# Cached keys stored with the head dimension first and loaded unturned, values fetched by indirect transfers from POOL

## The chip, the core and the metric

The kernel runs on one core of a Trainium2 chip. Time is device microseconds (us) of one execution, the median of several. Engines: PE multiplies matrices, ACT and DVE work on PSUM and SBUF, POOL on SBUF only, and SP issues transfers (DMA). Each engine runs its own instructions in order and meets the others at semaphores.

## The reference, cut to what matters

Two layers are added to x (8 sequences of 128 tokens, width 512). The second contains an attention over a paged cache, and that is where the change lies:

```
L = NPP * PSIZE                                   # 16 pages of 32 keys = 512
kc = k_cache[block_table].reshape(bsz, L, HK, D)  # 8 key heads, D = 128
vc = v_cache[block_table].reshape(bsz, L, HK, D)
k_all = jnp.concatenate([kc, k], axis=1)          # and 128 new keys: 640
v_all = jnp.concatenate([vc, v], axis=1)
scores = jnp.einsum('bqhd,bkhd->bhqk', q, k_all) * SCALE
scores = jnp.where(valid[:, None, None, :], scores, -1e+30)
probs = jax.nn.softmax(scores, axis=-1)
o = jnp.einsum('bhqk,bkhd->bqhd', probs, v_all)
return jnp.einsum('bse,de->bsd', o.reshape(bsz, seqlen, HQ * D), Wo)
```

Ahead of it stands an adapter layer, behind it a gated mixture of 64 small experts.

## The kernel before

Three blocks run one after the other, with a barrier of all engines between them: `layer0` (to 111 us), `attention` (to 1260 us) and `layer1_ffn`.

`attention` works in 64 units, one for each pair of key head (u // 8) and sequence (u % 8), with four query heads in each. float32 products are made of three products of float32r halves, so every operand is split into a `_hi` part (a rounding copy) and a `_lo` part (the rest). In unit u:

- PE (`unit`, L818) makes the scores of u, in between the projections of u+1 (`project_kv`, `project_q`), turns the exponentials block by block (`p_turn`, L807), adds the output projection of u-1 (`output`, L801), and multiplies by the values (`pv`, L814). Within that, `turn` (L766) turns what the scores of u+1 need: the four 128x128 blocks of cached keys into PSUM bank `b_y` (L772), the new keys (L775), and the four query heads (L778).
- ACT makes the exponentials (L885), then the `_hi` parts. `turned` (L865) is that of the keys and queries just turned.
- DVE masks the scores and finds each row's maximum (`biggest`, L969), after the second of these normalizes the output of u-1 (`out_norm`, L1006), and makes the `_lo` parts.
- POOL splits the weights of the next group (L1036, L1038) and the cached values of u+1 (`values`, L1054, L1056), adds the rotary terms, and makes `oT_lo` (L1060).
- SP issues every transfer (`unit`, L710). For unit u these are: the turned activations of u+2 (`xT`, L72), the page numbers of u+2 read into registers (L57), the 16 pages of keys and values of u+2 (`load_kv`, L66; a page's 32 rows of 1 KB hold keys and values side by side) in portions of 8, 4 and 4, then the mask of u+2 (L686) and a piece of weights (L690). Between the portions stand the two legs of a round trip: `rden`, the reciprocals of the softmax sums of u, goes to DRAM (L694), and comes back to every partition as `bc` (L700). The second waits until the first has landed. `out_norm` needs `bc`.

The kernel's order is written out by hand. There are two buffers for what is loaded, chosen by u % 2, but one for `kT_hi` and `kT_lo`. Loops run over pairs of units, with the first and the last units outside.

Of the kernel before, what the change touches and what calls it, by code (L numbers as in the profile page):

```python
# [5 lines left out]
ALU = mybir.AluOpType  # L6
# [48 lines left out]
def page_numbers(nc, keep, u):  # L55

    return nc.values_load_multi_w_load_instructions(  # L57
        keep["pages"][0:1, bass.ds((u % B) * NPP, NPP)], engines=(mybir.EngineType.SP,), min_val=0, max_val=63)[1]


def load_kv(nc, sp, t, keep, u, slot, numbers, j0, j1):

    for j in range(j0, j1):
        at = PAGE * (j % 4)
        src = t["kv"][bass.ds(u // B, 1), bass.ds(numbers[j], 1)]
        sp.dma_start(keep["kv"][at:at + PAGE, slot, j // 4].rearrange("p a d -> p (a d)"),  # L66
                     src.rearrange("g o k n -> (g o k) n")).then_inc(keep["s_kv"][slot], 16)
# [8 lines left out]
def layer0(nc, t, dram, keep):  # L76


    with ExitStack() as ctx:  # L79
# [21 lines left out]
        seq_ci = sb("seq_ci", [B, 1], I32)  # L101
        seq_c = sb("seq_c", [B, 1])
# [65 lines left out]
        s_ids = sem("l0_ids")  # L168
        s_base = sem("l0_base")
# [36 lines left out]
        def _(sp):  # L206
# [49 lines left out]
            sp.dma_start(keep["pages"][:, :], t["pages"].rearrange("(o b) p -> o (b p)", o=1)).then_inc(s_ids, 16)  # L256
            next_w(2, 0)
# [14 lines left out]
            load_kv(nc, sp, t, keep, 0, 0, page_numbers(nc, keep, 0), 0, NPP)  # L272
            next_x(B - 1, 1)
            load_kv(nc, sp, t, keep, 1, 1, page_numbers(nc, keep, 1), 0, NPP // 2)
# [7 lines left out]
        @block.gpsimd  # L282
        def _(pool):
            G = nc.gpsimd

            def split_adapter(n, slot):

                pool.wait_ge(s_bhi, 3 * n + 3)
                G.tensor_tensor(w_lo[slot][:, HK2:KT, :], w_raw[slot][:, HK2:KT], w_hi[slot][:, HK2:KT, :].bitcast(F32),
                                ALU.subtract).then_inc(s_bpl, 1)  # L290

            def step(n, slot):
                if n < B - 2:
# [15 lines left out]
            schedule(step)  # L309

# [279 lines left out]
def attention(nc, t, dram, keep):  # L590

    with ExitStack() as ctx:
# [12 lines left out]
        xT, kv = keep["xT"], keep["kv"]  # L605
# [39 lines left out]
        s_xT, s_kv = keep["s_xT"], keep["s_kv"]  # L645
# [9 lines left out]
        s_kcT = sem("s_kcT")  # L655
# [28 lines left out]
        def _(sp):  # L684
# [20 lines left out]
            load_kv(nc, sp, t, keep, 1, 1, page_numbers(nc, keep, 1), NPP // 2, NPP)  # L705
# [32 lines left out]
        def _(pe):  # L738
# [27 lines left out]
            def turn(u, par):  # L766

                pe.wait_ge(s_kv[par], (u // 2) * 16 * NPP + 16 * NPP)
                if not isinstance(u, int) or u > 0:
                    pe.wait_ge(s_ya, u)  # L770
# [23 lines left out]
            def output(u):  # L794

                at = ((u // B) % 2) * WCOLS + WQ + WKV
                pe.wait_ge(s_ol, u + 1)
# [20 lines left out]
            def unit(u, par, n):  # L818

                pe.wait_ge(s_qkl, 3 * u + 3)  # L820
# [32 lines left out]
        def _(act):  # L853
# [10 lines left out]

            def turned(u, par):  # L865
                act.wait_ge(s_kcT, u + 1)
                A.activation(kT_hi[:, 0:L], b_y[:, :], ACT.Copy).then_inc(s_kch, 1)
# [14 lines left out]
            def unit(u, par, n):  # L882
# [8 lines left out]
                for k in range(KTILES):  # L891
                    p_hi(u, k)
                if n != "last":
                    turned(u + 1, 1 - par)

            own(0, 0)
# [9 lines left out]
        def _(dve):  # L906
# [115 lines left out]
        def _(pool):  # L1022
# [29 lines left out]
            def values(u, par):  # L1052
                wait_alone(pool, s_tick_pool, (s_kv[par], (u // 2) * 16 * NPP + 16 * NPP))
                G.tensor_copy(v_hi[:, par, 0:LT], kv[:, par, :, 1]).then_inc(s_vc, 1)  # L1054
                pool.wait_ge(s_vc, u + 1)
                G.tensor_tensor(v_lo[:, par, 0:LT], kv[:, par, :, 1], v_hi[:, par, 0:LT].bitcast(F32), ALU.subtract).then_inc(s_vs, 1)  # L1056
# [5 lines left out]
            def unit(u, par, n):  # L1062
# [5 lines left out]

# [5 lines left out]
            add_q(0)  # L1074
            values(0, 0)
            unit(0, 0, "first")
            with pool.Fori(0, (UNITS - 2) // 2) as i:
                unit(2 * i + 1, 1, "body")
                unit(2 * i + 2, 0, "body")
            unit(LAST, 1, "last")  # L1080
# [261 lines left out]
def program(nc, t, out):  # L1342
# [6 lines left out]
    with ExitStack() as ctx:  # L1349
# [3 lines left out]
        def sem(name):  # L1353
# [6 lines left out]
            "pages": sb("pages", [1, B * NPP], I32),  # L1360
            "raw": raw,

            "kv": raw.rearrange("p k d -> p (k d)").rearrange("p (s t a d) -> p s t a d", s=2, t=LT, a=2),
# [9 lines left out]
            "s_kv": [sem("s_kv0"), sem("s_kv1")],  # L1373
# [62 lines left out]
```

## Time and profile before

| | us |
|---|---|
| median of 3 runs | 1329.78 (1328.03 to 1333.34) |
| the profiled execution | 1334.84, with a span of 1333.0 |
| PE busy | 1261.0 (95% of the span) |
| DVE busy | 922.0 (69%) |
| ACT busy | 690.6 (52%) |
| POOL busy | 580.6 (44%) |
| mean busy share of the DMA engines in attention | three to four tenths |

PE's clock is at its full level in almost the whole span (mean 0.983). Issuing a transfer isn't counted as busy, so the table says nothing of SP: its load has to be read from the timeline of its queue. In the rows further down, the first number of a timeline row is its start and the second its length, both in us. An entry in square brackets is idle time of the engine just before it, with what ended it.

### The profile page before, as it was taken

The numbers are of one execution on the slowest core, as the hardware profiler recorded it, in microseconds if no ns is written. First come the engines' busy times: TensorE is split into PE (matmuls) and PEld (weight loads), VectorE is DVE, ScalarE is ACT, GpSimd is POOL, SyncE is SP. The second block draws the span as 40 slices with busy tenths as digits, with TensorE's granted clock in tenths as the row PEclk, the third lists the DMA queues.
The fourth block names the chain that finished last, engine by engine and source line by source line (L and its number), as shares of the span: only waits on it lengthen the run. The fifth ranks groups of instructions, "written<-read, shape, count | busy, mean of one in ns | idle before, by whom it ended". The sixth has DMA issues, their size and how long they took to land. (4 is left out here: it accounts for less than half of the span.)

```text
span 1333.0 us, 32818 instructions
## 1 busy us (share of the span) xinstructions
PE 1261.0 (95%) x7416; PEld 1101.3 (83%) x7416; DVE 922.0 (69%) x2281; ACT 690.6 (52%) x1912; POOL 580.6 (44%) x616
## 2 busy tenths in 40 slices
PE   4886999999999999999999999999999999999798
PEld 3775888888888888888888888888888888888686
DVE  6873777776777777777777777677767777677365
ACT  5442555555555555555555555555555555555221
POOL 2542444444444444444444444444444444444100
PEclk9897999999999999999999999999999999999899
DMA  7753433334333433334334433333334333433111
GB/s 256 240 200 127 107 84 99 103 102 105 105 107 108 97 97 101 100 100 107 105 105 108 106 87 103 97 104 106 105 105 108 105 96 98 97 105 78 55 40 40
DMA packets 112794, 143.30 MB, mean 108 GB/s; under 512 B 31347, under 2 KB 77308, under 8 KB 112772
## 3 DMA queue, kind: packets, MB, share of 16 engines
q1 hardware_dynamic: 110468, 136.76, 36.9%
q10 hardware_dynamic: 2304, 6.29, 1.2%
q8 instruction: 9, 0.15, 0.0%
q14 instruction: 13, 0.11, 0.0%
HBM read 134.43 MB, written 8.53 MB: 107 GB/s over the span
## 5 line engine op out<-in xcount | busy, mean ns | idle before, releaser
L885 ACT ACTIVATE P<-P,nb,rstd 128x640 f32<-128x640 f32 x256 | 235.2, 920 | 337.8 <-DVE nb L975 330.6
L969 DVE CUSTOM_DVE_ANT_0 P<-bank,mask 128x640 f32<-128x640 f32 x256 | 210.7, 823 | 121.4 <-PE bank L790 111.7
L876 ACT ACTIVATE pT_hi<-bank 128x512 fp32r<-128x512 f32 x320 | 179.3, 612 | 158.4 <-PE bank L807 158.4
L1060 POOL TENSOR_TENSOR oT_lo<-oT,oT_hi 128x512 fp32r<-128x512 f32 x64 | 83.0, 1297 | 408.1 <-ACT oT_hi L880 408.1
L951 DVE TENSOR_TENSOR pT_lo<-bank,pT_hi 128x512 fp32r<-128x512 f32 x320 | 201.5, 675 | 1.3 <-ACT pT_hi L876 1.3
L807 PEld LDWEIGHTS bank<-ident,P 128*128 128x128 f32 x1280 | 146.4, 140 | 60.3 <-ACT P L885 43.0
L807 PE MATMUL bank<-ident,P 128*128 128x128 f32 x1280 | 174.4, 275 | 18.8 <-ACT P L885 18.3
L762 PE MATMUL b_q<-wg_hi,xT 128*128 (+1 forms) x512 | 139.0, 393 | 0.0
L814 PE MATMUL b_o<-pT_hi,v_hi 128*128 128x512 f32 x320 | 137.2, 429 | 1.6 <-DVE pT_lo L951 1.6
L814 PE MATMUL b_o<-pT_lo,v_hi 128*128 128x512 f32 x320 | 126.4, 395 | 0.0
L814 PE MATMUL b_o<-pT_hi,v_lo 128*128 128x512 f32 x320 | 126.1, 394 | 0.0
L790 PE MATMUL bank<-kT_hi,qT_hi 128*128 128x320 f32 x512 | 117.6, 311 | 2.0 <-DVE qT_lo L947 1.8
L790 PE MATMUL bank<-kT_hi,qT_lo 128*128 128x320 f32 x512 | 117.2, 310 | 0.0
L790 PE MATMUL bank<-kT_lo,qT_hi 128*128 128x320 f32 x512 | 117.1, 310 | 0.0
L918 DVE TENSOR_TENSOR rot_a<-b_q,rope 128x512 f32<-128x512 f32 x64 | 44.3, 692 | 100.5 <-ACT junk L863 100.5
L762 PEld LDWEIGHTS b_q<-wg_hi,xT 128*128 128x128 f32 x512 | 94.0, 189 | 15.9
L1038 POOL TENSOR_TENSOR wg_lo<-wg_raw,wg_hi 128x640 f32 (+1 forms) x63 | 98.3, 1560 | 15.6 <-POOL wg_hi L1036 15.6
L790 PEld LDWEIGHTS bank<-kT_hi,qT_hi 128*128 128x128 f32 x512 | 87.1, 190 | 8.3 <-DVE qT_lo L947 2.2
L1006 DVE TENSOR_TENSOR oT<-b_o,bc 128x512 f32<-128x512 f32 x64 | 69.2, 1082 | 35.0 <-DMA bc<-rden_dram 33.1
L1042 POOL TENSOR_TENSOR rs_a<-ss,c_mul 128x5 f32<-128x5 f32 x64 | 12.6, 198 | 172.5 <-ACT junk L863 172.5
L754 PE MATMUL b_kv<-wg_hi,xT 128*128 (+1 forms) x512 | 83.6, 286 | 3.5 <-PEq L79 3.5
L790 PEld LDWEIGHTS bank<-kT_hi,qT_lo 128*128 128x128 f32 x512 | 86.1, 189 | 0.0
(205 smaller groups left out, 2674.7 us busy)
## 6 DMA issues: line engine op xcount, KB each, us to landing
xT<-x1T_dram SPq DMA_DIRECT2D x64, 512.0 KB, 4.0
raw<-in_kv SPq DMA_DIRECT2D x1024, 32.0 KB, 1.8
wg_raw<-in_wg SPq DMA_DIRECT2D x71, 320.0 KB, 3.0
bc<-rden_dram SPq DMA_DIRECT2D x64, 256.0 KB, 3.3
mask<-mask_dram SPq DMA_DIRECT2D x64, 160.0 KB, 3.2
raw<-in_loraT SPq DMA_DIRECT2D x4, 1024.0 KB, 5.7
w_raw<-in_loraT SPq DMA_DIRECT2D x4, 1024.0 KB, 6.5
x1T_dram<-base_raw ACTq DMA_DIRECT2D x8, 512.0 KB, 3.1
```

Source lines behind the costliest of these rows:

```text
L754: mm = PE.matmul(b_kv[:, 0:2 * HD], xT[:, par, a, k], w[:, bass.ds(at + WQ + 2 * HD * k, 2 * HD)], start=(m == 0), stop=(m == len(terms3) ...
L762: mm = PE.matmul(b_q[:, :], xT[:, par, a, k], w[:, bass.ds(at + GQ * k, GQ)], start=(m == 0), stop=(m == len(terms3) - 1))
L790: mm = PE.matmul(out[:, 512 * half:512 * half + NKEY // 2], a[:, q], k[:, NKEY // 2 * half:NKEY // 2 * (half + 1)], start=(m == 0), stop=( ...
L807: mm = PE.transpose(bank[(k % 4) // 2][:, 512 * (k % 2) + 128 * h:512 * (k % 2) + 128 * h + 128], P[:, h, 128 * k:128 * k + 128], ident[:, :])
L814: mm = PE.matmul(b_o[:, :], v[:, par, k], p[:, k % NPT], start=(k == 0 and m == 0), stop=(k == KTILES - 1 and m == 2))
L876: A.activation(pT_hi[:, k % NPT], bank[(k % 4) // 2][:, 512 * (k % 2):512 * (k % 2) + 512], ACT.Copy).then_inc(s_pth, 1)
L885: A.activation(P[:, h], P[:, h], ACT.Exp, bias=nb[:, h:h + 1], scale=rstd[:, par, h:h + 1], accum_out=den[:, h:h + 1]).then_inc(s_ex, 1)
L951: V.tensor_tensor(pT_lo[:, k % NPT], bank[(k % 4) // 2][:, 512 * (k % 2):512 * (k % 2) + 512], pT_hi[:, k % NPT].bitcast(F32), ALU.subtrac ...
L969: V.tensor_tensor_reduce(out=halves(P[:, h]), in0=bank[h % 2][:, :].rearrange("p (t n) -> p t n", t=2)[:, :, 0:NKEY // 2], in1=halves(mask ...
L1006: V.tensor_tensor(oT[:, :].rearrange("p (h s) -> p h s", h=REP), b_o[:, :].rearrange("p (h s) -> p h s", h=REP), bc[:, :, :].rearrange("p ...
L1038: G.tensor_tensor(w_lo[:, bass.ds(at, CH)], w_raw[:, par], w_hi[:, bass.ds(at, CH)].bitcast(F32), ALU.subtract).then_inc(s_ws, 1)
L1060: G.tensor_tensor(oT_lo[:, :], oT[:, :], oT_hi[:, :].bitcast(F32), ALU.subtract).then_inc(s_ol, 1)
```

## The change

The keys lie in DRAM as [key head, page, head dimension, 32 keys], so a page arrives as 128 rows (one per partition) of 128 bytes and needs no turn. The values lie apart, with 512 bytes per key. SP issues 16 transfers for a unit's keys, all ahead of `rden`. POOL issues four indirect transfers for a unit's values, each of 128 rows whose numbers stand in SBUF. The numbers are made once, at the end of `layer0`, from two small new inputs. `kT_hi` of the cached keys is made by ACT between two copies of `p_hi`, and `kT_lo` by POOL instead of DVE, both from SBUF.

```diff
+def load_k(nc, sp, t, keep, u, slot):
+    numbers = nc.values_load_multi_w_load_instructions(
         keep["pages"][0:1, bass.ds((u % B) * NPP, NPP)], engines=(mybir.EngineType.SP,), min_val=0, max_val=63)[1]
-def load_kv(nc, sp, t, keep, u, slot, numbers, j0, j1):
-    for j in range(j0, j1):
-        at = PAGE * (j % 4)
-        src = t["kv"][bass.ds(u // B, 1), bass.ds(numbers[j], 1)]
-        sp.dma_start(keep["kv"][at:at + PAGE, slot, j // 4].rearrange("p a d -> p (a d)"),
+    for j in range(NPP):
+        src = t["kT"][bass.ds(u // B, 1), bass.ds(numbers[j], 1)]
+        sp.dma_start(keep["kT"][:, slot, PAGE * j:PAGE * j + PAGE], ...).then_inc(keep["s_k"][slot], 16)
+def load_v(nc, pool, t, keep, u, slot):
+    rows = t["v"].rearrange("g o k n -> (g o k) n")
+    nc.gpsimd.tensor_copy(keep["row_at"][slot][:, :], keep["rows"][:, bass.ds(u * LT, LT)]).then_inc(keep["s_row"], 1)
+    wait_alone(pool, keep["s_row_tick"], (keep["s_row"], u + 1))
+    for a in range(LT):
+        pool.indirect_dma_start(keep["v"][:, slot, a], None, rows,
+                                bass.IndirectOffsetOnAxis(ap=keep["row_at"][slot][:, a:a + 1], axis=0)).then_inc(keep["s_v"][slot], 16)
...
         (layer0, SP)
-            load_kv(nc, sp, t, keep, 1, 1, page_numbers(nc, keep, 1), 0, NPP // 2)
+            load_k(nc, sp, t, keep, 1, 1)
         (layer0, POOL, at its end: ten small operations that make the row numbers)
+            pool.wait_ge(s_blo, 2 * B - 2)
+            load_v(nc, pool, t, keep, 0, 0)
+            load_v(nc, pool, t, keep, 1, 1)
...
         (attention, SP)
-            load_kv(nc, sp, t, keep, 1, 1, page_numbers(nc, keep, 1), NPP // 2, NPP)
...
-                    wait_alone(sp, s_tick_sp, (s_kcT, u + 1), (s_vs, u + 1))
-                    numbers = page_numbers(nc, keep, u + 2)
-                    load_kv(nc, sp, t, keep, u + 2, par, numbers, 0, NPP // 2)
+                    wait_alone(sp, s_tick_sp, (s_kch, u + 1), (s_klo, u + 1))
+                    load_k(nc, sp, t, keep, u + 2, par)
                 rden_out(u, par)
                 if more:
                     load_mask(u + 2, par)
-                    load_kv(nc, sp, t, keep, u + 2, par, numbers, NPP // 2, 3 * NPP // 4)
                 rden_in(u, n == "first")
-                if more:
-                    load_kv(nc, sp, t, keep, u + 2, par, numbers, 3 * NPP // 4, NPP)
...
         (attention, PE: turn)
-                for k in range(LT):
-                    mm = PE.transpose(b_y[:, 128 * k:128 * k + 128], kv[:, par, k, 0], ident[:, :])
-                mm.then_inc(s_kcT, 1)
...
         (attention, ACT)
+            def cached_hi(u, par):
+                act.wait_ge(s_k[par], (u // 2) * 16 * NPP + 16 * NPP)
+                A.activation(kT_hi[:, 0:L], kT[:, par], ACT.Copy).then_inc(s_kch, 1)
                 for k in range(KTILES):
                     p_hi(u, k)
+                    if k == 1 and n != "last":
+                        cached_hi(u + 1, 1 - par)
...
         (attention, DVE: turned)
-                dve.wait_ge(s_kch, u + 1)
-                V.tensor_tensor(kT_lo[:, 0:L], b_y[:, :], kT_hi[:, 0:L].bitcast(F32), ALU.subtract).then_inc(s_qkl, 1)
...
         (attention, POOL)
+            def cached_lo(u, par):
+                pool.wait_ge(s_kch, u + 1)
+                G.tensor_tensor(kT_lo[:, 0:L], kT[:, par], kT_hi[:, 0:L].bitcast(F32), ALU.subtract).then_inc(s_klo, 1)
+            def unit(u, par, n, more=True):
+                if more:
+                    wait_alone(pool, s_tick_pool, (s_vs, u + 1))
+                    load_v(nc, pool, t, keep, u + 2, par)
```

On SP's queue, in the loop of `attention`, this stands between the last pages ahead of `rden` and the return of `bc`. Before:

```order
L66 ISA
L66 DMA raw<-in_kv 32x256
L694 DMA rden_dram<-rden 128x4
L686 ISA
L686 DMA mask<-mask_dram 128x640
L66 ISA
L66 DMA raw<-in_kv 32x256
...
L51 REGISTER_ALU x2
L700 DMA bc<-rden_dram 128x512
```

And now:

```order
L61 ISA
L61 DMA raw<-in_kT 128x32
L717 DMA rden_dram<-rden 128x4
L709 ISA
L709 DMA mask<-mask_dram 128x640
L51 REGISTER_ALU x2
L723 DMA bc<-rden_dram 128x512
```

The four page transfers between the two legs of the round trip, and four behind the second, have moved ahead of the first. Their number in a unit is 16 as before, and each now has 128 rows instead of 32.

On POOL's queue, in the same loop, from the start of a unit. Before:

```order
L1060 TENSOR_TENSOR oT_lo<-oT,oT_hi 128x512
L1041 ISA
L1042 TENSOR_TENSOR rs_a<-ss,c_mul 128x5
L1043 ISA
L1044 TENSOR_TENSOR rs_b<-rs_a,c_add 128x5
L1045 REGISTER_ALU
L1046 TENSOR_TENSOR rstd<-rs_b,c_pow 128x5
L1049 REGISTER_ALU
L1050 TENSOR_TENSOR rot_a<-rot_a,rot_b 128x512
```

And now:

```order
L67 COPY row_at1<-rows 128x4
L51 REGISTER_ALU
L70 DMA raw<-in_v,row_at1 128x128 x4
L1081 REGISTER_ALU
L1082 TENSOR_TENSOR oT_lo<-oT,oT_hi 128x512
...
L1068 TENSOR_TENSOR rot_a<-rot_a,rot_b 128x512
L1078 TENSOR_TENSOR kT_lo<-raw,kT_hi 128x512
```

A copy and four indirect transfers stand ahead of `oT_lo`, and `kT_lo` behind the rotary sum, ahead of the weights.

## Rows read from the trace of the kernel before

**Rows 1.** Waits of the whole span: who waited for whom, us, times, longest.
```profile
DVE oT L1006 <- DMA bc<-rden_dram: 33.1, 50, 1.3
PE bank L807 <- ACT P L885: 18.3, 34, 3.3
```

**Rows 2.** Timeline of SP's queue, one unit near the middle.
```profile
605.30 0.35 SPq L72 DMA_DIRECT2D xT<-x1T_dram  x1
611.34 4.30 SPq L66 DMA_DIRECT2D raw<-in_kv  x8
615.75 0.35 SPq L694 DMA_DIRECT2D rden_dram<-rden  x1
...
616.89 1.99 SPq L66 DMA_DIRECT2D raw<-in_kv  x4
619.22 0.35 SPq L700 DMA_DIRECT2D bc<-rden_dram  x1
...
622.79 0.35 SPq L72 DMA_DIRECT2D xT<-x1T_dram  x1
```

**Rows 3.** Waits of SP's queue for `rden`, whole span.
```profile
SPq L52 <- DVE rden L988: 21.7, 3, 14.6
```

**Rows 4.** Timeline of SP's queue: `xT` issued in unit 1, and in unit 61.
```profile
143.90 0.35 SPq L72 DMA_DIRECT2D xT<-x1T_dram  x1
```
```profile
1203.75 0.36 SPq L72 DMA_DIRECT2D xT<-x1T_dram  x1
```

**Rows 5.** Timeline of DVE, `out_norm` and the reciprocals: the same unit, then two late ones.
```profile
604.92 1.09 DVE L1006 TENSOR_TENSOR oT<-b_o,bc 128x512 f32<-128x512 f32 x1 [0.33 <-DMA bc<-rden_dram]
609.20 0.18 DVE L988 RECIPROCAL rden<-den 128x4 f32<-128x4 f32 x1 [1.08 <-ACT P L885]
...
1207.97 0.18 DVE L988 RECIPROCAL rden<-den 128x4 f32<-128x4 f32 x1 [1.08 <-ACT P L885]
...
1225.22 0.18 DVE L988 RECIPROCAL rden<-den 128x4 f32<-128x4 f32 x1 [1.08 <-ACT P L885]
```

**Rows 6.** Timeline of DVE: the first reciprocal of the attention.
```profile
136.01 0.18 DVE L988 RECIPROCAL rden<-den 128x4 f32<-128x4 f32 x1 [1.08 <-ACT P L885]
```

**Rows 7.** Timeline of PE: the turn of the cached keys, and what follows it.
```profile
614.94 0.60 PE L772 MATMUL b_y<-ident,raw 128*128 128x128 f32 x4
615.38 0.27 PE L775 MATMUL b_kv<-ident,krot_a 128*128 128x128 f32 x1
```

**Rows 8.** The last unit but one on SP's queue, with no pages to load.
```profile
1225.51 0.35 SPq L694 DMA_DIRECT2D rden_dram<-rden  x1
1227.43 0.35 SPq L700 DMA_DIRECT2D bc<-rden_dram  x1
```

**Rows 9.** Line L694: from issue of `rden` to its landing.
```profile
DMA to landing us min/median/max: 1.4/1.4/3.1
```

**Rows 10.** Durations of single issues (ns min/median/max): pages, `bc`; and one of 128 short rows, in layer0's timeline.
```profile
L66 SPq DMA_DIRECT2D raw<-in_kv x1024: 315/316/1452, 83.8 to 1218.7; - x171
```
```profile
L700 SPq DMA_DIRECT2D bc<-rden_dram x64: 320/350/350, 139.3 to 1244.0; - x64
```
```profile
1.55 0.42 SPq L225 DMA_DIRECT2D tok<-in_tok  x1
```

**Rows 11.** The page: packets of SP's transfers, MB, share of 16 engines' span.
```profile
q1 hardware_dynamic: 110468, 136.76, 36.9%
```

**Rows 12.** Timeline of POOL in the same unit, and PE's output projection.
```profile
607.03 1.30 POOL L1060 TENSOR_TENSOR oT_lo<-oT,oT_hi 128x512 fp32r<-128x512 f32 x1 [6.20 <-ACT oT_hi L880]
...
616.86 1.30 POOL L1056 TENSOR_TENSOR v_lo<-raw,v_hi 128x512 fp32r<-128x512 f32 x1
```
```profile
610.07 1.17 PE L801 MATMUL b_y<-wg_hi,oT_hi 128*128 x4
```

**Rows 13.** POOL's first work in the attention, and its idle time at the barrier.
```profile
111.68 3.52 POOL L1024 MEMSET yacc<- 128x4096 f32 x1 [7.27 <-POOLq L79]
```

More of the change, by code:

```diff
@@ L101, in layer0 @@
         seq_ci = sb("seq_ci", [B, 1], I32)
+        pages = sb("page_no", [128, B * LT], I32)
+        pages_f = sb("page_f", [128, B * LT])
+        row_in = sb("row_in", [128, 1])
         seq_c = sb("seq_c", [B, 1])
@@ L168, in layer0 @@
         s_ids = sem("l0_ids")
+        s_pages = sem("l0_pages")
+        s_rows = sem("l0_rows")
         s_base = sem("l0_base")
@@ L256, in _ @@
             sp.dma_start(keep["pages"][:, :], t["pages"].rearrange("(o b) p -> o (b p)", o=1)).then_inc(s_ids, 16)
+            for q in range(4):
+                sp.dma_start(pages[32 * q:32 * q + 32, :], t["pages_by_row"][q:q + 1, :].to_broadcast([32, B * LT])).then_inc(s_pages, 16)
+            sp.dma_start(row_in[:, :], t["row_in"]).then_inc(s_pages, 16)
             next_w(2, 0)
@@ L309, in _ @@
             schedule(step)
+            pool.wait_ge(s_pages, 80)
+            G.tensor_copy(pages_f[:, :], pages[:, :]).then_inc(s_rows, 1)
+            pool.wait_ge(s_rows, 1)
+            G.tensor_scalar(pages_f[:, :], pages_f[:, :], float(PAGE), row_in[:, 0:1], ALU.mult, ALU.add).then_inc(s_rows, 1)
+            pool.wait_ge(s_rows, 2)
+            for g in range(HK):
+                G.tensor_scalar(keep["rows"][:, B * LT * g:B * LT * (g + 1)], pages_f[:, :], float(64 * PAGE * g), None, ALU.add).then_inc(s_rows, 1)
+            pool.wait_ge(s_rows, 2 + HK)
+            pool.wait_ge(s_blo, 2 * B - 2)
+            load_v(nc, pool, t, keep, 0, 0)
+            load_v(nc, pool, t, keep, 1, 1)
         @block.vector
@@ L654, in attention @@
         s_pv = sem("s_pv")
-        s_kcT = sem("s_kcT")
+        s_klo = sem("s_klo")
         s_qkT = sem("s_qkT")
@@ L796, in output @@
                 at = ((u // B) % 2) * WCOLS + WQ + WKV
+                if not isinstance(u, int) or u > 0:
+                    pe.wait_ge(s_ya, u + 1)
                 pe.wait_ge(s_ol, u + 1)
@@ L818, in unit @@
             def unit(u, par, n):
-                pe.wait_ge(s_qkl, 3 * u + 3)
+                pe.wait_ge(s_klo, u + 1)
+                pe.wait_ge(s_qkl, 2 * u + 2)
                 scores(u, (0, 1))
@@ L1052, in values @@
             def values(u, par):
[L1053 to L1054 removed]
+                wait_alone(pool, s_tick_pool, (s_v[par], (u // 2) * 16 * LT + 16 * LT))
+                G.tensor_copy(v_hi[:, par, 0:LT], v[:, par]).then_inc(s_vc, 1)
                 pool.wait_ge(s_vc, u + 1)
[L1056 removed]
+                G.tensor_tensor(v_lo[:, par, 0:LT], v[:, par], v_hi[:, par, 0:LT].bitcast(F32), ALU.subtract).then_inc(s_vs, 1)
+            def cached_lo(u, par):
+                pool.wait_ge(s_kch, u + 1)
+                G.tensor_tensor(kT_lo[:, 0:L], kT[:, par], kT_hi[:, 0:L].bitcast(F32), ALU.subtract).then_inc(s_klo, 1)
             def out_lo(u):
@@ L1074, in _ @@
             add_q(0)
+            cached_lo(0, 0)
             values(0, 0)
             unit(0, 0, "first")
-            with pool.Fori(0, (UNITS - 2) // 2) as i:
+            with pool.Fori(0, (UNITS - 4) // 2) as i:
                 unit(2 * i + 1, 1, "body")
                 unit(2 * i + 2, 0, "body")
-            unit(LAST, 1, "last")
+            unit(LAST - 2, 1, "body")
+            unit(LAST - 1, 0, "body", more=False)
+            unit(LAST, 1, "last", more=False)
             out_lo(LAST)
@@ L1359, in program @@
             "rope": sb("rope", [128, B, 2, 2, HD]),
-            "pages": sb("pages", [1, B * NPP], I32),
+            "rows": sb("rows", [128, UNITS * LT], U32),
+            "row_at": [sb("row_at0", [128, LT], U32), sb("row_at1", [128, LT], U32)],
+            "s_row": sem("s_row"),
+            "s_row_tick": sem("s_row_tick"),
             "raw": raw,
-            "kv": raw.rearrange("p k d -> p (k d)").rearrange("p (s t a d) -> p s t a d", s=2, t=LT, a=2),
+            "kT": raw[:, 0:2],
+            "v": raw[:, 2:4].rearrange("p s (t d) -> p s t d", t=LT),
             "xT": sb("xT", [128, 2, 2, KT, 128], F32R),
@@ L1372, in program @@
             "s_xT": [sem("s_xT0"), sem("s_xT1")],
-            "s_kv": [sem("s_kv0"), sem("s_kv1")],
+            "pages": sb("pages", [1, B * NPP], I32),
+            "s_k": [sem("s_k0"), sem("s_k1")],
+            "s_v": [sem("s_v0"), sem("s_v1")],
             "s_wraw": [sem("s_wraw0"), sem("s_wraw1")],
@@ L1401 @@
     wg = np.concatenate([wg, ffn.reshape(128, B - 1, CH).transpose(1, 0, 2)], 0)
-    kv = np.stack([a("L1_cond_k_cache"), a("L1_cond_v_cache")], 3)
-    kv = kv.transpose(2, 0, 1, 3, 4).reshape(HK, kv.shape[0], PAGE, 2 * HD)
     laid = {
@@ L1417 @@
         "wg": wg,
-        "kv": kv,
+        "kT": a("L1_cond_k_cache").transpose(2, 0, 3, 1),
+        "v": a("L1_cond_v_cache").transpose(2, 0, 1, 3),
         "keysT": a("L1_ffn_keys").T,
```

20 lines of the change are left out of this document (8 added, 12 removed).

## The prediction

> **What bounds the kernel now.** The page says PE, busy 95% of the span. I read the waits first, to see whether something still holds PE up. Two entries matter [rows 1]: DVE waited for `bc` in 50 of 64 units, and PE waited 34 times for the exponentials, 18.3 us in all. Both are short, but they belong together. DVE works in order, and behind `out_norm` stand the maxima of heads 2 and 3, then their exponentials, then PE's turn of them. So the arrival of `bc` can set the pace although no single wait looks like much.
>
> Who sets the arrival of `bc`? SP's queue [rows 2]. The reader is to look for a hole in it, and there is none that a semaphore explains. From one `xT` to the first page pass 6.04 us (reading sixteen page numbers into registers), eight pages take 4.41, then come `rden`, the mask, four pages, `bc`, four pages and weights, and after 17.49 us the next `xT`. `rden` was ready on DVE at 609.38 [rows 5], and SP came to it at 615.75: 6.4 us late. In the whole span SP waited for `rden` only three times [rows 3]. So **SP never rests, and is behind**. Its mean round from unit 1 to unit 61 is (1203.75 - 143.90) / 60 = 17.66 us [rows 4].
>
> The mean distance of DVE's reciprocals over 62 units is (1225.22 - 136.01) / 62 = 17.57 us [rows 5, 6], the same pace but for the lead that SP had at the start. Where `bc` came in time, the distance is 1225.22 - 1207.97 = 17.25 us [rows 5]. That is PE's floor. So the attention is bound by SP's instruction stream, with PE only 0.3 to 0.4 us per unit below it. What the change does to SP's round decides; what it takes from PE is worth something only if SP gets out of the way.
>
> **PE, ACT and DVE.** The four turns cost 615.38 - 614.94 = 0.44 us per unit [rows 7], so PE's floor goes to 17.25 - 0.44 = 16.81 us. ACT's copy of the keys is moved, not removed, into a pause of about 2 us in which ACT waits for the next turned block. DVE loses one subtraction of 0.67 us. None of these is the bound, so they give nothing in the body. If SP were not there, this part would be worth (17.57 - 16.81) x 62 = 47 us.
>
> **SP's round.** The number of page transfers stays 16, and with them the register work and the page numbers. Three things differ.
>
> 1. The round trip of `rden` is no longer covered. Before, 3.47 us passed from `rden` to `bc`, of which four pages took 619.22 - 616.89 = 2.33 [rows 2], and that was enough for the landing. Now only the mask stands between them, 3.47 - 2.33 = 1.14 us of issue. The landing takes at least 1.4 us [rows 9], and where nothing stood between the legs, SP came to `bc` after 1.92 us [rows 8]; the longest landing was 3.1. The round gets longer by 0.26 at least, 0.78 by rows 8, 1.96 at most. I take 0.78, since rows 8 are this very wait on this queue.
> 2. Each page transfer has 128 rows instead of 32. A page's issue took 316 ns and that of `bc`, which has 128 rows, 350 [rows 10]: 16 x 0.034 = 0.54 us. The bounds are nothing (`bc` is at times issued in 320 ns) and 16 x (0.42 - 0.316) = 1.66 us, by the issue of `tok`, 128 rows of one number, at the start. A gain has no row for it, since the 32-row form is the shortest there. I take 0.54, by the steady row.
> 3. Four waits stay four, and the new ones (`s_kch`, `s_klo`) are met long before: SP is a good half unit behind the splits of unit u when it asks for them. No price.
>
> SP's round becomes 17.66 + 0.78 + 0.54 = **18.98 us**, between 17.92 and 21.28. That is above PE's floor at both ends. Over 61 rounds: 61 x 1.32 = +80.5 us.
>
> **The transfers themselves.** Keys go from 1 KB packets to 128-byte ones, 2048 for a unit. SP's packets took 0.369 x 16 x 1333 / 110468 = 0.071 us each on average [rows 11], at a mean of 1.24 KB, so a short one costs no more. That bounds the keys at 2048 x 0.071 / 16 = 9.1 us of a round, on top of at most 6.5 (36.9% of 17.66) for all that flows now. It fits into 18.98, and hides under SP's issues. If a landing is late, it is `rden`'s, which now follows sixteen page transfers directly; the upper bound in 1 covers that.
>
> **POOL.** Its last work in a unit ends at 616.86 + 1.30 = 618.16, 8.96 us behind the reciprocal at 609.20, and it then idles 6.20 us before `oT_lo` [rows 5, 12]. `kT_lo` adds 1.30 (the price of `v_lo`, same shape), so the values are issued from 10.26 us on. `oT_lo` starts 2.17 us ahead of the next reciprocal, and PE takes its result 1.74 us after it ends (610.07 - 608.33). With a round of 18.98 there is room for 18.98 - 2.17 - 10.26 + 1.74 = 8.29 us, less 0.2 for the copy: an indirect transfer may cost POOL 2.0 us before anyone notices. No row shows one. From below I take SP's own issue of 0.35, from above the 1.30 of a POOL operation over 128x512; since POOL must work out 128 rows, I take 1.3. So it is hidden in the body. The Trainium skill, "DMA: Bandwidth & Descriptors", section "Latency and other measured facts", puts the first byte of a transfer generated on POOL at about 1 us against 600 ns for the hardware path; by that estimate it would be hidden as well. No row here shows either.
>
> It is not hidden at the end of `layer0`. There POOL idles 7.27 us before the barrier [rows 13]. It now gets ten small operations (0.2 us each, 2.0) and two sets of 0.2 + 4 x 1.3. That is 12.8 us, so the barrier comes 5.5 us later; between 0 (at 0.35 each: 5.2 us, hidden) and 5.5.
>
> **The first unit.** SP must wait for `kT_lo` of unit 0 before it loads unit 2, then read the page numbers and issue sixteen pages before `rden`. `kT_lo` of unit 0 is done at about 124.4, then come 5.7 for the numbers, 16 x 0.55 + 0.54 for the pages: 139.4 for a `rden` that was issued at 136.3. +3.1.
>
> **The end.** The last two units have no pages, so PE's 0.44 counts there, and the last `bc` came with 0.7 us to spare: -1.6.
>
> **The sum**, against the profiled execution: 1334.84 + 80.5 + 5.5 + 3.1 - 1.6 = 1422.3. The median of the runs shown lies 1334.84 - 1329.78 = 5.06 us lower, so **1417**.
>
> **Rivals.**
>
> - **SP gets out of the way** (faster). The Trainium skill, "Perfetto Trace Analysis", section "DMA Optimizations", says that where descriptor generation is the bottleneck, balancing the transfers over the engines that can issue them may help. By that, the values on POOL relieve SP. As a mechanism here: SP's round would have to fall from 17.66 below 16.81, that is, 128 rows of 128 bytes would have to be issued 0.1 us faster each than 32 rows of 1 KB, and the round trip would have to hide. Then 1334.84 - 47 + 5.5 + 3.1 - 1.6 = 1294.8, or 1290 on the scale of the median. Against it: sixteen issues stay sixteen, and no row shows a shorter issue. 7%.
> - **SP's round stays as it is.** Shorter issues pay exactly for the round trip. Only the start is lost: 1334.84 + 8.6 - 1.6 = 1341.8, or 1337. 5%.
> - **POOL takes over** (slower than my forecast). If an indirect transfer costs more than 2.0 us, `oT_lo` is late, PE waits before the output projection, and each unit grows by 4 x (cost - 2.0). At 3 us: +4 x 62 = 248 us and 14 more at the barrier, 1417 + 262 = 1679. Against it: POOL's whole operations over 128x512 take 1.3 us. 12%.
> - **The issues back up.** Sixteen transfers of 128 rows in a row might be issued as slowly as `tok` at the start (0.42), and the landing of `rden` behind them be the longest seen. Round 21.28: 1334.84 + 61 x 3.62 + 7 = 1562.7, or 1558. A page issue of 1.45 us exists [rows 10], so the queue can hold SP up. 12%.
>
> **How the numbers follow.** The forecast, 1417, has 64%. Its own terms are uncertain between the cheap ends (1334.84 + 61 x 0.26 + 3.1 - 1.6 - 5.06 = 1347) and, with the dear issue but the likely round trip, 1334.84 + 61 x 2.44 + 7 - 5.06 = 1486. I put the range from 1345 to 1490: below it lie the faster case and most of the unchanged one, above it POOL and part of the backed-up issues, together two in ten or little more. Half a per cent, 6.6 us, is about what a measurement of this kernel can tell from no change. Faster by more than that: 7%. Within it: 4%. Slower: 89%, since even the cheapest end of my own case is 17 us up.
>
> **What would show it.** In the profile of the changed kernel SP's queue should again have no pause but one, between `rden` and `bc`, with 1.9 us from one to the other, and a distance of about 19 us from `xT` to `xT`. DVE should wait for `bc` in nearly every unit, 2 us each, and PE as long for the exponentials. The keys' issue should be 350 ns. POOL's four transfers should end before `oT_hi` is there. I am wrong if DVE doesn't wait for `bc` (then PE's floor of 16.81 shows), or if PE waits for POOL before the output projection.

## The result, and the profile after

The changed kernel takes **1393.77 us** (median of 4 runs, 1389.08 to 1397.17), against 1330.62 of the kernel before (4 runs). The ratio is 1.047 (95% interval 1.043 to 1.051): 63 us slower. The forecast was 1417, with a range of 1345 to 1490. The profiled execution took 1389.08, the lowest of its four, and that of before 1334.84, the highest shown. So 54 of the 63 us stand between the two traces, and the rest is spread between executions.

The page of the changed kernel, its engines, its two transfer queues (packets, MB, share of 16 engines' span), and POOL's new transfers:

```profile
PE 1249.6 (90%) x7160; PEld 1086.5 (78%) x7160; DVE 888.3 (64%) x2217; ACT 698.1 (50%) x1912; POOL 924.5 (67%) x1010
...
q1 hardware_dynamic: 209108, 120.00, 35.9%
q0 software_dynamic: 8192, 16.79, 3.6%
...
L70 POOL DMA_INDIRECT raw<-in_v,row_at x256 | 249.2, 973 | 114.9 <-issue 62.2
```

SP's packets nearly doubled in number against [rows 11], at nearly the same share of the DMA engines (35.9% against 36.9%). POOL rose from 44% to 67% busy, PE fell from 95% to 90%. PE's own work shrank, and PE waits more; whether POOL's work costs anything, run 3 tests. The waits, as in [rows 1]:

```profile
DVE oT L1024 <- DMA bc<-rden_dram: 90.8, 51, 4.8
PE bank L821 <- ACT P L902: 74.3, 49, 4.4
...
POOL oT_lo L1082 <- ACT oT_hi L897: 35.0, 15, 11.0
```

It is the same chain as before, longer: `bc` late, then the maxima, the exponentials, PE's turn. PE's idle time grew from 1333.0 - 1261.0 = 72.0 to 1387.0 - 1249.6 = 137.4 us, by 65: 56 of it are this wait (18.3 to 74.3), and the barrier below gives 10 more. The span grew by 54 only, since PE's busy time is 11 us less. POOL's row says that `oT_hi` was still missing in only 15 of 64 units when POOL came to `oT_lo` (before, POOL idled 408.1 us there, in all 64). PE waited for `oT_lo` in 2 units. The waits of SP's queue name the new one (compare [rows 3]):

```profile
SPq L52 <- DMA rden_dram<-rden: 45.0, 64, 2.0
SPq L52 <- DVE rden L1006: 22.8, 2, 14.5
```

In all 64 units SP now waits for `rden` to land. It waits for DVE to make `rden` in two only: it is still always behind. Two units of SP's queue, the counterpart of [rows 2]:

```profile
597.00 8.96 SPq L61 DMA_DIRECT2D raw<-in_kT  x16
606.07 0.36 SPq L717 DMA_DIRECT2D rden_dram<-rden  x1
606.62 0.34 SPq L709 DMA_DIRECT2D mask<-mask_dram  x1
609.22 0.33 SPq L723 DMA_DIRECT2D bc<-rden_dram  x1
609.89 0.33 SPq L713 DMA_DIRECT2D wg_raw<-in_wg  x1
610.55 0.33 SPq L76 DMA_DIRECT2D xT<-x1T_dram  x1
616.51 8.79 SPq L61 DMA_DIRECT2D raw<-in_kT  x16
625.43 0.35 SPq L717 DMA_DIRECT2D rden_dram<-rden  x1
...
627.02 0.33 SPq L723 DMA_DIRECT2D bc<-rden_dram  x1
```

From `rden` to `bc` pass 3.15 us in the first unit and 1.59 in the second. That is the whole pattern: over 61 rounds the distance is at most 1.68 us in two thirds, over 1.9 in 18 (3.15 at most), and 1.86 in the mean. The rounds are 18.02 and 18.27 us in turn when the landing is prompt, and mostly 18.5 to 19.8 when it isn't. `xT` of unit 1 and of unit 61 (compare [rows 4]):

```profile
148.48 0.34 SPq L76 DMA_DIRECT2D xT<-x1T_dram  x1
```
```profile
1255.36 0.34 SPq L76 DMA_DIRECT2D xT<-x1T_dram  x1
```

The mean round is (1255.36 - 148.48) / 60 = **18.45 us**, against 17.66: +0.79, and 47 us over 60 rounds. The reciprocals of units 0, 61 and 62 on DVE's timeline answer to [rows 5, 6]:

```profile
139.35 0.18 DVE L1006 RECIPROCAL rden<-den 128x4 f32<-128x4 f32 x1 [1.08 <-ACT P L902]
```
```profile
1262.73 0.18 DVE L1006 RECIPROCAL rden<-den 128x4 f32<-128x4 f32 x1 [1.08 <-ACT P L902]
...
1279.51 0.18 DVE L1006 RECIPROCAL rden<-den 128x4 f32<-128x4 f32 x1 [1.08 <-ACT P L902]
```

The first is 3.3 us later than before. Between units 0 and 61 lie 1123.4 us instead of 1072.0: +51.4 (47 of it are SP's rounds; the rest is the longer first round and the later landing of `bc`, each once). The last distance, with no pages left to issue, is 16.78 instead of 17.25: -0.5. That adds up to the 54 (3.3 + 51.4 - 0.5).

What single issues cost, and their landing: the keys (ns), then the landing of `rden`, then that of `bc` (us):

```profile
L61 SPq DMA_DIRECT2D raw<-in_kT x1024: 332/333/728, 76.3 to 1269.0; - x171
```
```profile
DMA to landing us min/median/max: 1.4/1.4/2.9
```
```profile
DMA to landing us min/median/max: 3.3/4.8/6.6
```

A key transfer of 128 rows is issued in 333 ns, 17 more than a page of 32 rows. `rden` lands in the median as before [rows 9]. `bc` takes 4.8 us, where the page before gave 3.3. Why, a row of the windows shows (us, busy time of PE, PEld, DVE, ACT, POOL, clock, DMA share, GB/s), for 612 to 616 us:

```profile
612.00:616.00 4.00, 3.11 (x15) 2.28 (x13) 1.79 (x4) 0.91 (x3) 1.93 (x4) 1.00 0.98 300
```

`bc`, a piece of weights and `xT` (256, 320 and 512 KB) are now issued within 1.4 us, and the DMA engines are 98% busy moving them. Before, four pages stood behind `bc`, and of the stretches of 4 us from 596 to 628 none had a share over 0.75. That this is why `bc` lands later is argued from these rows; run 2 adds that short packets and POOL's transfers aren't needed for it.

POOL in the same unit, after `v_lo` (compare [rows 12]):

```profile
607.13 1.29 POOL L1074 TENSOR_TENSOR v_lo<-raw,v_hi 128x512 fp32r<-128x512 f32 x1
608.68 0.19 POOL L67 COPY row_at<-rows 128x4 uint32 x1 [0.26 <-POOL v_lo L1074]
609.69 1.05 POOL L70 DMA_INDIRECT raw<-in_v,row_at  x1 [0.82 <-POOL row_at L67]
611.05 0.96 POOL L70 DMA_INDIRECT raw<-in_v,row_at  x1 [0.30 <-issue]
...
615.97 1.26 POOL L1082 TENSOR_TENSOR oT_lo<-oT,oT_hi 128x512 fp32r<-128x512 f32 x1 [1.46 <-ACT oT_hi L897]
```

The start of the attention, PE's first product on the core before (idle at the barrier in brackets), then now, with POOL's first fill (compare [rows 13]):

```profile
111.87 1.19 PE L754 MATMUL b_kv<-wg_hi,xT 128*128 128x256 f32 x4 [3.49 <-PEq L79]
```
```profile
115.90 1.20 PE L772 MATMUL b_kv<-wg_hi,xT 128*128 128x256 f32 x4 [13.80 <-PEq L83]
```
```profile
115.71 3.51 POOL L1042 MEMSET yacc<- 128x4096 f32 x1 [2.10 <-POOLq L83]
```

PE stands 10.3 us longer at the barrier. The clock time of the barrier is only 4.0 us later, because `layer0` itself happened to run 6.3 us faster in this execution (its last turn on PE began at 101.44 instead of 107.72). In the other runs of the changed kernel with this `layer0` the fill starts between 117.8 and 123.3, and the same last turn between 103.3 and 108.9: the profiled execution had an early `layer0`, which is luck.

### The profile page after: what moved, and what is told of

Read it like the earlier page. It is cut to its first block and busy times, and to the rows that moved or that the text cites. A ratio compares the mean times of both kernels' runs of the same rounds, so it can differ in the third digit from the quotient of the medians.

```text
span 1387.0 us, 32832 instructions
## 1 busy us (share of the span) xinstructions
PE 1249.6 (90%) x7160; PEld 1086.5 (78%) x7160; DVE 888.3 (64%) x2217; ACT 698.1 (50%) x1912; POOL 924.5 (67%) x1010
## 3 DMA queue, kind: packets, MB, share of 16 engines
q1 hardware_dynamic: 209108, 120.00, 35.9%
## 5 line engine op out<-in xcount | busy, mean ns | idle before, releaser
L70 POOL DMA_INDIRECT raw<-in_v,row_at x256 | 249.2, 973 | 114.9 <-issue 62.2
L821 PE MATMUL bank<-ident,P 128*128 128x128 f32 x1280 | 180.5, 282 | 74.5 <-ACT P L902 74.3
L821 PEld LDWEIGHTS bank<-ident,P 128*128 128x128 f32 x1280 | 151.1, 144 | 116.7 <-ACT P L902 99.6
L1056 POOL TENSOR_TENSOR wg_lo<-wg_raw,wg_hi 128x640 f32 (+1 forms) x63 | 99.1, 1574 | 15.5 <-POOL wg_hi L1054 15.5
```

Source lines behind the costliest of these rows:

```text
L70: pool.indirect_dma_start(keep["v"][:, slot, a], None, rows, bass.IndirectOffsetOnAxis(ap=keep["row_at"][slot][:, a:a + 1], axis=0)).then_ ...
L821: mm = PE.transpose(bank[(k % 4) // 2][:, 512 * (k % 2) + 128 * h:512 * (k % 2) + 128 * h + 128], P[:, h, 128 * k:128 * k + 128], ident[:, :])
L1056: G.tensor_tensor(w_lo[:, bass.ds(at, CH)], w_raw[:, par], w_hi[:, bass.ds(at, CH)].bitcast(F32), ALU.subtract).then_inc(s_ws, 1)
```

## The experiments

The theory: SP's instruction stream stays the bound, and the 63 us are two terms of its round (the round trip of `rden` uncovered, and dearer issues) and a later start. The rivals: the values' transfers hold POOL, and with it PE; the short packets delay `rden`; PE's own work matters after all.

**1. The portions put back.** The changed kernel with its key transfers in portions of 8, 4 and 4, as before.

```diff
-                    load_k(nc, sp, t, keep, u + 2, par)
+                    numbers = load_k(nc, sp, t, keep, u + 2, par, None, 0, NPP // 2)
                 rden_out(u, par)
                 if more:
                     load_mask(u + 2, par)
+                if more:
+                    load_k(nc, sp, t, keep, u + 2, par, numbers, NPP // 2, 3 * NPP // 4)
                 rden_in(u, n == "first")
+                if more:
+                    load_k(nc, sp, t, keep, u + 2, par, numbers, 3 * NPP // 4, NPP)
...
```

> The changed kernel with its sixteen key pages issued in portions of 8, 4 and 4 around the two legs of the round trip, as the kernel before has them. Theory (SP's round is the bound, and the uncovered round trip is the larger part of its growth): the distance from rden to bc goes back to 3.5 us with four pages inside it, SP's round from a mean of 18.45 to 17.9 us (17.49 and 17.75 in turn, plus 16 x 0.017 for the dearer issues), and the time from 1394 to about 1361. Rival (the 128-byte packets and the indirect transfers slow SP or the landings, wherever the pages stand): round and time stay within 5 us of 1394.

Measured: 1352.56 us, 1.016 of before (1.014 to 1.019). Its waits, and two successive `xT` on SP's queue:

```profile
DVE oT L1030 <- DMA bc<-rden_dram: 62.8, 48, 3.1
PE bank L827 <- ACT P L908: 47.7, 49, 3.3
```
```profile
618.62 0.33 SPq L78 DMA_DIRECT2D xT<-x1T_dram  x1
...
636.27 0.33 SPq L78 DMA_DIRECT2D xT<-x1T_dram  x1
```

The rounds alternate again, 17.65 and 17.93 us, and SP no longer waits for the landing. The order alone was worth 41 us, 8 more than expected. Of the 22 us that are left, 19 or 20 are the start (about 9: the fill starts at 121.04) and +0.17 us in each round (10 over 61), not the 0.54 of the forecast. The rest is within what executions differ by.

**2. The order alone, in the kernel before.** All sixteen pages (keys and values, 32 rows of 1 KB) ahead of `rden`. Nothing else differs.

```diff
-                    load_kv(nc, sp, t, keep, u + 2, par, numbers, 0, NPP // 2)
+                    load_kv(nc, sp, t, keep, u + 2, par, numbers, 0, NPP)
...
-                    load_kv(nc, sp, t, keep, u + 2, par, numbers, NPP // 2, 3 * NPP // 4)
...
-                    load_kv(nc, sp, t, keep, u + 2, par, numbers, 3 * NPP // 4, NPP)
```

> The kernel before, complete, with all sixteen pages (32 rows of 1 KB) ahead of rden, as the changed kernel orders them. Theory: the uncovered round trip alone lengthens SP's round from 17.66 by 1.6 - 1.14 = 0.45 us, and the time from 1330 by 27 to 1357; if rden also lands late behind sixteen pages, as it does in every few rounds of the changed kernel, up to 18 us more, 1375. Rival (most of the loss comes with the 128-byte packets): under 1340.

Measured: 1369.21 us, 1.029 (1.027 to 1.032), +39 us. SP's wait and two of its rounds:

```profile
SPq L52 <- DMA rden_dram<-rden: 44.3, 64, 2.2
```
```profile
597.92 0.35 SPq L694 DMA_DIRECT2D rden_dram<-rden  x1
...
599.70 0.33 SPq L700 DMA_DIRECT2D bc<-rden_dram  x1
...
615.80 0.35 SPq L694 DMA_DIRECT2D rden_dram<-rden  x1
...
618.45 0.33 SPq L700 DMA_DIRECT2D bc<-rden_dram  x1
```

The same wait as in the changed kernel (45.0), the same mean from `rden` to `bc` (1.86), the same late landings (14 of 61 over 1.9 us, the longest 3.43), and `bc` lands in 4.8 us too. None of it needs short packets or POOL. SP's mean round is 18.23 us (the `xT` of units 1 and 61 are issued at 143.67 and 1237.25), 0.56 above before, although 0.72 more of the landing is uncovered. Runs 1 and 2 meet from both sides: 39 for the order, 22 for the rest, 61 of 63.

**3. The values' transfers taken out of the loop.** POOL keeps the first two sets; from unit 2 on the values are old data.

```diff
-                if more:
-                    wait_alone(pool, s_tick_pool, (s_vs, u + 1))
-                    load_v(nc, pool, t, keep, u + 2, par)
```

> The changed kernel without the indirect transfers of the values inside the attention's loop; the values of units 0 and 1 are used throughout. It leaves out the loading of values. Theory (SP's base round of 18.02 and 18.27 is its own; only the late landings of rden, 0.3 us per round on average, and the longer way of bc, 4.8 instead of 3.3 us, could come from the values' transfers): 1376 if they cause the late landings, 1394 if they don't. Rival (POOL's six microseconds per unit for these transfers hold up oT_lo and with it PE): the time falls by more than 30 us, below 1364.

Measured: 1396.74 us, 1.050 (1.047 to 1.053), no faster than the changed kernel. SP's and POOL's waits:

```profile
SPq L52 <- DMA rden_dram<-rden: 49.8, 64, 2.1
```
```profile
POOL oT_lo L1082 <- ACT oT_hi L897: 378.2, 64, 11.0
```

POOL is idle again for 378 us, and nobody is faster for it. The rival on POOL falls, and so does the thought that its transfers delay `rden`.

**4 and 5. No page numbers.** Both kernels with the pages 0 to 15 of each head, so that nothing is read into SP's registers (the data are others).

```diff
-    numbers = nc.values_load_multi_w_load_instructions(...)
-        src = t["kT"][bass.ds(u // B, 1), bass.ds(numbers[j], 1)]
+        src = t["kT"][bass.ds(u // B, 1), j:j + 1]
```

The changed kernel:

> The changed kernel with pages 0 to 15 for every unit, so SP reads no page numbers (5.4 us less in its round). It leaves out the page table for the keys. Theory (SP is the bound, PE comes next): the round falls to PE's floor of 16.81 us, DVE no longer waits for bc, and the time is 1394 - 58 x (18.44 - 16.81) - 5 = about 1295. Rival (POOL comes next, whose work of a unit and the four transfers just fill 16.8 us): a round of 17.2 to 17.6 and 1315 to 1340. Rival (SP isn't the bound): 1394.

The kernel before:

> The kernel before with pages 0 to 15 for every unit, so SP reads no page numbers. It leaves out the page table. Theory (the kernel before is bound by SP, too, just above PE's floor of 17.25 us): DVE's waits for bc vanish, the distance of the reciprocals falls from 17.57 to 17.25 us, and the time from 1330 by 62 x 0.32 = 20 us to 1310. Rival (PE is the bound and SP's load a coincidence): within 3 us of 1330.

Measured: 1312.68 us, 0.985 (0.981 to 0.988), and 1311.42, 0.985 (0.982 to 0.988). With the same edit the changed kernel loses 81 us and the kernel before 19, and the 63 between them shrink to 1. That 1 is itself a sum: the first reciprocal still comes 11.1 us later (146.42 against 135.33), and the 62 distances behind it, 17.06 us in the mean instead of 17.23, win 10.5 back. So what lives on SP's queue is what the change adds in the body, and the start is a cost beside it. In the first SP now waits for others, and DVE's reciprocals stand 16.78 and 17.25 us apart in turn:

```profile
SPq L52 <- POOL wg_lo L1054: 286.9, 61, 6.2
```
```profile
588.95 0.18 DVE L1004 RECIPROCAL rden<-den 128x4 f32<-128x4 f32 x1 [1.08 <-ACT P L900]
...
605.73 0.18 DVE L1004 RECIPROCAL rden<-den 128x4 f32<-128x4 f32 x1 [1.08 <-ACT P L900]
```

(the next one is at 622.98). 16.78 is PE's new floor, as worked out (16.81), and only every other unit reaches it. POOL's `oT_lo` waits for `oT_hi` in 3 units of the whole span, so POOL works without rest up to it: once SP is out of the way, POOL looks to be next, some 0.2 us per unit above PE. The 1295 of the theory was 18 us too low, and the rival on POOL the nearer one. Run 11 tests that rival.

**6. A cheaper PE under SP's bound.** The kernel before with one of the four turns of cached keys from unit 1 on; the other three blocks are left out.

```diff
-                for k in range(LT):
+                for k in range(LT) if isinstance(u, int) and u == 0 else (LT - 1,):
```

> The kernel before with one of the four turns of cached keys in every unit but the first (0.33 us less of PE per unit). It leaves out the turn of three blocks. Theory (SP's round of 17.66 us is the bound): PE's saving disappears into its wait for the exponentials, and the time stays within 3 us of 1330. Rival (PE is the bound): 62 x 0.33 = 20 us less, 1310.

Measured: 1329.18 us (10 runs), 1.000 (0.998 to 1.002). The turns that the change saves on PE are worth nothing while SP sets the pace.

**7. Gathering keys and values together.** The kernel before with its layout and its turns, but no page issued by SP: POOL loads keys and values of a unit with four indirect transfers (128 rows of 1 KB), with the same row numbers as in the change.

```diff
-                    numbers = page_numbers(nc, keep, u + 2)
-                    load_kv(nc, sp, t, keep, u + 2, par, numbers, 0, NPP // 2)
...
         (POOL)
+                    load_kv(nc, pool, t, keep, u + 2, par)
```

> The kernel before, complete, with its layout of keys beside values and its turn, but the pages fetched by four indirect transfers from POOL, 128 rows of 1 KB each; SP issues no pages and reads no numbers. Theory: SP is out of the way, PE's floor with the turn is 17.25 us, POOL has 1.3 us less than in the changed kernel and keeps up: 1311 as with fixed pages, plus 4 us for the later barrier, 1315. Rival (rows of 1 KB cost POOL twice those of 512 bytes): POOL's set takes 10 us instead of 6, the unit about 19.5 us, and the time 1450.

Measured: 1320.55 us, 0.993 (0.990 to 0.995), where 1315 was expected. SP's first wait, and POOL's transfers on the page:

```profile
SPq L52 <- DVE rden L991: 592.4, 64, 16.9
```
```profile
L61 POOL DMA_INDIRECT raw<-in_kv,row_at x256 | 250.0, 977 | 115.0 <-issue 62.2
```

The four transfers were there in the change as well, at the same price on POOL (973 ns). There they took nothing from SP, since the keys still needed sixteen. Here they take all sixteen, and the kernel is faster than before, though PE turns the keys as it did.

**8. SP's other transfers to ACT.** The changed kernel; ACT issues `xT`, the mask and the weights at the end of its unit.

```diff
+            def loads(u, par, weights):
+                act.wait_ge(s_qp, u + 1)
+                load_x1T(act, dram, keep, u + 2, par)
+                act.dma_start(mask[:, par], ...)
+                if weights:
+                    act.wait_ge(s_ws, u + B + 1)
+                    act.dma_start(w_raw[:, par], ...)
...
         (the issues of xT, the mask and the weights on SP go)
```

> The changed kernel, complete, with xT, mask and weights issued by ACT at the end of a unit, where it waits 5 us for the maxima; SP keeps the page numbers, the keys and the round trip. Theory: SP's round falls by about 2 us to 16.4, below PE's floor of 16.81 and POOL's 17.0, and the time comes to what the run with fixed pages gave, 1313. Rival (three issues more on ACT, 1.1 us, delay the exponentials by as much): 1313 + 60 = 1370.

Measured: 1334.96 us (10 runs), 1.004 (1.001 to 1.006), a miss of 22. The bound moved as meant, `bc` is waited for no more, and two other waits came:

```profile
PE b_kv L765 <- DMA xT<-x1T_dram: 14.1, 24, 1.7
```
```profile
SPq L52 <- DMA rden_dram<-rden: 82.2, 64, 2.6
...
SPq L52 <- POOL kT_lo L1083: 28.3, 30, 10.9
```

In 24 units `xT` lands too late for PE. SP waits longer for the landing, as the mask between the two legs is gone too.

**9. The same, with `kT_lo` back on DVE**, at the end of DVE's unit, to relieve POOL.

```diff
+                dve.wait_ge(s_kch, u + 1)
+                V.tensor_tensor(kT_lo[:, 0:L], kT[:, par], kT_hi[:, 0:L].bitcast(F32), ALU.subtract).then_inc(s_klo, 1)
-                    cached_lo(u + 1, 1 - par)
```

> The same, and kT_lo of the cached keys is made by DVE again, now from SBUF, instead of POOL. Theory (with SP relieved, POOL is next, since its work of 10.25 us behind the reciprocal and 6.1 us for the values just fill 16.8): POOL gets 1.3 us of room, every unit takes PE's floor of 16.81 us, and the time is 1313 - 62 x 0.2 = 1300. Rival (POOL was not what made the run with fixed pages alternate between 16.78 and 17.25 us): 1313 or more.

Measured: 1386.9 us, 1.045 (1.040 to 1.049), against 1300 expected: a clear miss.

```profile
SPq L52 <- DVE kT_lo L969: 76.8, 51, 10.6
```
```profile
PE b_kv L765 <- DMA xT<-x1T_dram: 54.4, 48, 2.0
```

SP may not load the next keys before `kT_lo` is made from that buffer. On DVE it stands at the end of the unit, behind the `_lo` parts of the exponentials, and in 51 units SP stood waiting for it, ahead of its page numbers. I had looked at the load of the engines and not at what is queued behind the wait.

What held PE up was `xT`: this wait grew from 14.1 to 54.4 us, by 40 of the 43 between the two traces (spans of 1334.0 and 1377.0), while PE's wait for the exponentials was 7.4 us, in 4 units. ACT issues `xT` 6.67 us behind the reciprocal in both runs (median), but it landed in 5.0 us instead of 4.2 (median). In run 8 SP's `bc` goes out 1.78 us ahead of `xT`, and in run 9 at the same time (0.04 us behind, medians). So the late SP seems to reach PE through two large transfers that now start together; no run isolates that.

**10. Portions and ACT together** (and `kT_lo` on POOL, as in the change), `xT` a unit earlier than in run 8; four key transfers stand between the legs, four behind.

```diff
+                act.wait_ge(s_qp, u + 2)
+                load_x1T(act, dram, keep, u + 3, 1 - par)
...
```

> The changed kernel, complete, with pages in portions of 8, 4 and 4, and xT, mask and weights issued by ACT, xT one unit earlier than in e6_act, so that it lands before PE asks. Theory: SP is out of the way (a round of 16.0), PE no longer waits for xT, and what is left is POOL's 16.8 to 17.25 us: 1313 as with fixed pages. Rival (ACT's issues delay the exponentials): no better than the 1335 of e6_act.

Measured: 1307.55 us, 0.983 (0.981 to 0.985), 5 us better than expected. PE waits neither for `xT` nor for the exponentials in the body, and SP for `kT_lo` in 3 units instead of 30.

**11. And the row numbers' copy between `v_hi` and `v_lo`.** The copy, and the 0.82 us that each first transfer waits for it, are meant to lie beside `v_lo`.

```diff
             def values(u, par, numbers=True):
...
+                if numbers:
+                    row_numbers(nc, keep, u + 2, par)
...
```

> The same, and POOL copies the row numbers between v_hi and v_lo, where their latency of 1.1 us is hidden, instead of right ahead of the indirect transfers. Theory (POOL is next once SP is relieved): POOL gets 1.1 us of room, all units take PE's floor of 16.8 us, 1313 - 62 x 0.2 = 1300, better than both kernels. Rival (POOL isn't next): as e12_split_act.

Measured: **1299.92 us**, 0.978 (0.975 to 0.980), faster than both kernels. Two of its reciprocals, 16.95 us apart (the one ahead of them is 16.82 earlier), and the wait of POOL's first transfer in a unit:

```profile
598.06 0.18 DVE L1026 RECIPROCAL rden<-den 128x4 f32<-128x4 f32 x1 [1.08 <-ACT P L916]
...
615.01 0.18 DVE L1026 RECIPROCAL rden<-den 128x4 f32<-128x4 f32 x1 [1.08 <-ACT P L916]
```
```profile
POOL raw L76 <- POOL v_lo L1096: 60.7, 62, 1.0
```

That is near PE's floor in all but a few units. The wait wasn't hidden, though: the first transfer now waits behind `v_lo`, 0.98 us in each of 62 units. Between the end of `v_lo` and that transfer there were 0.26 + 0.19 + 0.82 = 1.27 us in run 10 (a wait, the copy, a wait). So 0.29 us are saved and not the 1.1 that were expected, and the longer of the two distances fell by as much (17.25 to 16.95). The edit touches POOL's chain alone and brings 7.6 us, so POOL was next in run 10. The layout does bring what it can, once its issues don't stand in the way: 11.5 us below the 1311.42 that the old layout reached with no page numbers at all.

## Why the prediction was right, and where its sizes were off

The direction, the mechanism and the range held. The sum was 23 us too high: the issue and, less, the round trip were too dear, and the barrier too cheap. Trace against trace it was 33 too high (1422.3 against 1389.08). The 10 between the two are luck: of the kernel before a slow execution was profiled, and of the changed one the fastest.

- **"SP never rests, and is behind."** Right. Runs 4 and 5 remove what the change adds in the body by edits to SP's stream alone, and run 6 shows that PE's saving is worth nothing there.
- **The round trip, 0.78 us in each round, by rows 8.** Right in kind and nearly in size. The mean from `rden` to `bc` is 1.86 us against 1.14 of bare issue: 0.72. But it isn't one steady 0.78. The usual landing costs 0.5, and the late ones, which the prediction kept for the upper bound only, add 0.24 in the mean. The price itself was in part luck. Rows 8 show one of two units with nothing between the legs; the last one took 1.54 us (1242.43 to 1243.97 on SP's queue), near the usual landing now, and the 1.92 that was taken happens to lie near the mean with the late ones in it. In the round it counts for less than its 0.72: by run 2 the order adds 0.56, and 39 us in all, where the forecast said 48.
- **The issue, 16 x 0.034 = 0.54 us.** This is the term that was mis-sized. The price was read from `bc`, "by the steady row". The keys' own issue is 333 ns, so the sum is 0.27; by run 1 the round grew by 0.17. Worth 33 us in the forecast, 10 in the kernel. `bc` itself, whose form didn't change, was issued in 331 ns in the changed kernel: its 350 was a poor stand-in.
- **SP's round, 18.98 us.** It is 18.45, inside its bounds of 17.92 and 21.28. At the 0.56 and 0.17 that runs 2 and 1 show, the two terms above account for the miss of 0.53 (0.22 and 0.37).
- **No price for the new waits.** Right: no wait for `s_kch` shows, and one of 5 us for `s_klo` in the whole span. Run 9 shows how near that was, when `kT_lo` comes at another place.
- **The transfers are hidden.** Right for the keys: their median landing is 1.6 us, and the share of the DMA engines stayed at 36%. Not foreseen was that `bc`, weights and `xT` collide once no pages stand between them. It has no price here, since DVE's next `rden` is ready 7.7 us before SP issues it (598.36 to 606.07); that is argued from the reserve, no run isolates it.
- **POOL, 1.3 us for each transfer, 2.0 before anyone notices.** Right that it is hidden (run 3). But the sign that was named, that the four transfers end before `oT_hi` is there, held in 15 of 64 units only: POOL came with less to spare than the sum of its room said. A transfer takes 0.95 us plus 0.30 until the next, and the copy costs 0.82 of waiting, which had been left out. `v_lo` ended 10.24 us behind the reciprocal (608.42 - 598.18), where 10.26 was worked out. The Trainium skill, "DMA: Bandwidth & Descriptors", section "Latency and other measured facts", puts the first byte of a transfer generated on POOL at about 1 us. The rows here show POOL's own time of 0.95 us and, in run 7, a median landing of 2.7 us for 128 KB; the first byte itself no run shows.
- **The barrier, +5.5.** Too cheap: PE waits 10.3 us longer there, and in run 1 the fill starts 9.4 us later than before. That it came only 4.0 us later in the profiled execution is the early `layer0`. The work on POOL was 15.5 us (98.10 to 113.61), not 12.8: the small operations took 3.5, and the waits for the copies and the gaps between transfers were left out. And 2.1 us pass from POOL's last to its first behind the barrier, which were left out as well.
- **The first unit, +3.1.** From the fill to the first `rden` it is 26.1 us instead of 24.6: +1.5.
- **The end, -1.6.** 17.25 became 16.78, twice: about -1.
- **The rivals.** "SP gets out of the way" was put at 7% for this change, and it didn't. The rule named beside it, that balancing transfers over the engines that can issue them may help where descriptor generation is the bottleneck (the Trainium skill, "Perfetto Trace Analysis", section "DMA Optimizations"), is what runs 7, 10 and 11 carry out, and they agree: 1320.55, 1307.55 and 1299.92. In the change itself 16 issues stayed 16. "POOL takes over" and "the issues back up" did not come; the longest landing did (3.15 us), but only now and then.

## What to carry to other kernels

Where a queue of issues is the bound, count instructions, not bytes: a layout that saves matrix work, or an engine that takes half of the data, gives nothing unless issues leave that queue. What stands between the two legs of a round trip is cover; moving it ahead of the first leg costs the landing in every round, and leaves what follows the second leg to collide with it. Before work moves to an idler engine, ask who may not start until it is done, and what is queued behind that wait: here a subtraction, moved from POOL to an engine with room but to a late place on it, came with a loss of 52 us (1334.96 to 1386.9).

## What the runs showed of the hardware beyond this

- An indirect transfer of 128 rows costs POOL 0.95 us and a gap of 0.30 us, whether its rows have 512 bytes (973 ns in the mean) or 1 KB (977 ns). The first of four waits 0.82 us behind a copy of 128x4 numbers that POOL itself made just before, and 0.98 us behind `v_lo` when the copy stands ahead of that (run 11).
- The landing of a 2 KB transfer that is issued right behind sixteen others takes 1.4 us in the median, whether the sixteen have 128-byte or 1 KB packets, and at most 2.9 and 3.2. In 18 and 14 of 61 rounds it was so late that `bc` went out over 1.9 us behind `rden`. Why some rounds and not others stays open.
- PE idled 3.32 us for late exponentials and went on at 618.43. Its granted clock was 0.50 (the lower of its two levels, 1.2 GHz) from 619.9 to 622.0 us and full again behind that, and four matmuls of the output projection took 2.05 us instead of 1.17. The mean clock fell from 0.983 to 0.968. PE's busy time is 1249.6 us here and 1234.8 in run 1, with the same work and a mean clock of 0.98. Under SP's bound these 15 us cost nothing that a run here separates.
